# Adding product tiles together on VectorE and GpSimd before a sum over partitions, in a pairwise-interaction tower on one core

### What is the reference?

```python
e = jnp.stack([tbl_0[ids[:, 0]], ..., tbl_39[ids[:, 39]]], axis=1)
p = e[:, rowidx]
q = e[:, colidx]
z = jnp.einsum('bie,fie,bif->bi', p, param, q)
h = jnp.concatenate([z, dense_ctx], axis=1)
h = jnp.maximum(h @ W_top1 + b_top1, 0.0)
h = jnp.maximum(h @ W_top2 + b_top2, 0.0)
y = h @ W_top3
```

### What does the change do?

In quarters 2 to 4 the six rounds of quads 1 to 3 (jobs below 32) are added by VectorE, in one addition of 128x2048 numbers each, ahead of the products of jobs 13, 16, 19, 22, 28 and 31; four of the six had a DMA before, two (rounds at jobs 12 and 26) were not added. In quads 4 to 6 of the same quarters GpSimd adds every third round (at jobs 40, 54, 66, 80 and 92), which was not added before. GpSimd's addition of a round is split: its first half comes after the second job of the round, its second half after the last. Quarter 1, and the thirds behind job 98, stay as they were. The weights have four slots for three, the output row lies in `h2` and no longer in a tile of its own, and the load of the layers' weights is moved from job 18 to job 72 of quarter 1.

```diff
@@ -55,7 +55,7 @@
 END = QUARTERS * JOBS
 CHUNK = 5
 CHUNKS = JOBS // CHUNK
-W_SLOTS = 3
+W_SLOTS = 4
 NAT_SLOTS = 7
 Q_SLOTS = 6
 U_SLOTS = 3
@@ -143,21 +143,27 @@
     first, jobs, _ = ROUNDS[r]
     if jobs != 4 or t == 0 and first < START[6] or t == QUARTERS - 1 and first >= JOBS - 13:
         return None
+    if t > 0 and first < START[4]:
+        return "vector"
     i = [m for m in range(len(ROUNDS)) if ROUNDS[m][1] == 4].index(r)
     if i % 3 == 2:
-        return "pool" if t == QUARTERS - 1 and first > START[7] - 3 else None
+        return "pool" if t == QUARTERS - 1 or t > 0 and first < START[7] else None
     return "dma"
 ROUND_END = {(t, jobs[-1]): r for (t, r), jobs in ROUND_JOBS.items() if len(jobs) == 4}
-FOLD_DMA, FOLD_POOL = {}, {}
+HALF_END = {(t, jobs[1]): r for (t, r), jobs in ROUND_JOBS.items() if len(jobs) == 4}
+FOLD_DMA, FOLD_POOL, FOLD_VECTOR = {}, {}, {}
 for _t, _n in sorted(ROUND_END):
     _r = ROUND_END[_t, _n]
     if added_by(_t, _r) == "dma":
         FOLD_DMA[_t, _r] = len(FOLD_DMA)
     elif added_by(_t, _r) == "pool":
         FOLD_POOL[_t, _r] = len(FOLD_POOL)
+    elif added_by(_t, _r) == "vector":
+        FOLD_VECTOR[_t, _r] = len(FOLD_VECTOR)
 def place_products():
@@ -213,6 +219,20 @@
     return (t + 1) * JOBS + (13, 19, 25, 31)[m] + 3 * part
+def place_vector_additions():
+    pieces = [h1_position(0, m, part) - JOBS for m in range(H1 // P) for part in range(2)]
+    out = {}
+    for t, r in FOLD_VECTOR:
+        at = min(n for n in pieces if n > ROUND_JOBS[t, r][-1] and (t, n) not in out)
+        out[t, at] = r
+    return out
+VECTOR_ADDS = place_vector_additions()
 def h2_position(t, m):
     return (t + 1) * JOBS + 44 + 5 * m
@@ -243,13 +263,14 @@
         z_t = sb("z_t", [P, KT, QB])
         h1 = sb("h1", [P, H1 // P, QB])
         h2 = sb("h2", [P, H2 // P, QB])
-        y_row = sb("y_row", [1, QB])
         w1_sb = sb("w1_sb", [P, KT, H1])
         w2_sb = sb("w2_sb", [P, H1 // P, H2])
         w3_sb = sb("w3_sb", [P, H2 // P])
         b1_sb = sb("b1_sb", [P, H1 // P])
         b2_sb = sb("b2_sb", [P, H2 // P])
         ident = sb("ident", [P, P])
+        y_row = h2[0:1, 0, :]
         two = sb("two", [P, 62])
         four = sb("four", [P, 60])
@@ -272,6 +293,7 @@
         prod_ready = sem("prod_ready")
         folded = [sem(f"folded_{s}") for s in range(FOLD_SEMS)]
         pool_folded = sem("pool_folded")
+        vector_folded = sem("vector_folded")
         summed = sem("summed")
         z_copied = sem("z_copied")
         tail_ready = sem("tail_ready")
@@ -368,7 +390,7 @@
             for j in range(END):
                 for t, p in pairs_at[j]:
                     spread_pair(t, p)
-                if j == START[3]:
+                if j == START[6]:
                     sp.dma_start(w1_sb[:], w1).then_inc(mlp_weights_loaded, DMA)
                     sp.dma_start(w2_sb[:], w2).then_inc(mlp_weights_loaded, DMA)
                     sp.dma_start(w3_sb[:], w3).then_inc(mlp_weights_loaded, DMA)
@@ -393,6 +415,12 @@
                     in_offset=bass.IndirectOffsetOnAxis(ap=ids_sb[:, t, col:col + 1], axis=0),
                 ).then_inc(gathered[g % NAT_SLOTS], DMA)
+            def add_pair(fold, k):
+                low, high = (t * JOBS + m for m in ROUND_JOBS[fold][2 * k:2 * k + 2])
+                pool.wait_ge(prod_ready, high + 1)
+                return nc.gpsimd.tensor_tensor(prod[:, PROD_SLOT[low], :, :], prod[:, PROD_SLOT[low], :, :],
+                                               prod[:, PROD_SLOT[high], :, :], ALU.add)
             pool.wait_ge(ids_loaded, DMA)
             for j in range(END):
                 for t, p, n in gathers_at[j]:
@@ -400,18 +428,18 @@
                         pool.wait_ge(ids_rest_loaded, DMA)
                     gather(t, p, n)
                 t, n = divmod(j, JOBS)
+                fold = t, HALF_END.get((t, n))
+                if fold in FOLD_POOL:
+                    add_pair(fold, 0)
                 fold = t, ROUND_END.get((t, n))
-                if fold in FOLD_DMA or fold in FOLD_POOL:
+                if fold in FOLD_POOL:
+                    add_pair(fold, 1).then_inc(pool_folded, 1)
+                elif fold in FOLD_DMA:
                     pool.wait_ge(prod_ready, j + 1)
                     low, high = (PROD_SLOT[t * JOBS + m] for m in ROUND_JOBS[fold][:2])
-                if fold in FOLD_DMA:
                     nc.gpsimd.dma_start(prod[:, low:low + 2, :, :], prod[:, high:high + 2, :, :], accum_op=ALU.add
                                         ).then_inc(folded[FOLD_DMA[fold] % FOLD_SEMS], DMA)
-                elif fold in FOLD_POOL:
-                    for k in range(2):
-                        add = nc.gpsimd.tensor_tensor(prod[:, low + k, :, :], prod[:, low + k, :, :],
-                                                      prod[:, high + k, :, :], ALU.add)
-                    add.then_inc(pool_folded, 1)
         @block.scalar
         def _(act):
@@ -433,15 +461,16 @@
             def relu_h2(t, m):
                 act.wait_ge(x_ready, x_number["h2", t, m] + 1)
+                if m == 0 and t > 0:
+                    act.wait_ge(y_stored, t * DMA)
                 nc.scalar.activation(h2[:, m, :], x_ps[:], ACT.Relu, bias=b2_sb[:, m:m + 1]).then_inc(x_taken, 1)
             def copy_y(t):
                 act.wait_ge(x_ready, x_number["y", t, 0] + 1)
-                if t > 0:
-                    act.wait_ge(y_stored, t * DMA)
-                nc.scalar.activation(y_row[:], x_ps[0:1, :], ACT.Copy).then_inc(x_taken, 1)
+                nc.scalar.activation(y_row, x_ps[0:1, :], ACT.Copy).then_inc(x_taken, 1)
                 act.wait_ge(x_taken, x_number["y", t, 0] + 1)
-                act.dma_start(out[:, t * QB:t * QB + QB], y_row[:]).then_inc(y_stored, DMA)
+                act.dma_start(out[:, t * QB:t * QB + QB], y_row).then_inc(y_stored, DMA)
             def copy_z(t, b):
                 act.wait_ge(summed, t * NB + b + 1)
@@ -475,15 +504,15 @@
                 act.wait_ge(tail_ready, m + 1)
                 nc.scalar.activation(h1[:, m, :], u_banks[:, m, :], ACT.Relu, bias=b1_sb[:, m:m + 1]
                                      ).then_inc(tail_taken, 1)
+            act.wait_ge(y_stored, (QUARTERS - 1) * DMA)
             for m in range(H2 // P):
                 act.wait_ge(tail_ready, H1 // P + m + 1)
                 nc.scalar.activation(h2[:, m, :], u_banks[:, 4 + m, :], ACT.Relu, bias=b2_sb[:, m:m + 1]
                                      ).then_inc(tail_taken, 1)
             act.wait_ge(tail_ready, H1 // P + H2 // P + 1)
-            act.wait_ge(y_stored, (QUARTERS - 1) * DMA)
-            nc.scalar.activation(y_row[:], x_ps[0:1, :], ACT.Copy).then_inc(y_copied, 1)
+            nc.scalar.activation(y_row, x_ps[0:1, :], ACT.Copy).then_inc(y_copied, 1)
             act.wait_ge(y_copied, 1)
-            act.dma_start(out[:, (QUARTERS - 1) * QB:], y_row[:]).then_inc(y_stored, DMA)
+            act.dma_start(out[:, (QUARTERS - 1) * QB:], y_row).then_inc(y_stored, DMA)
             act.wait_ge(y_stored, QUARTERS * DMA)
         @block.vector
@@ -491,6 +520,12 @@
             sums_done = 0
             for j in range(END):
                 t, n = divmod(j, JOBS)
+                if (t, n) in VECTOR_ADDS:
+                    fold = t, VECTOR_ADDS[t, n]
+                    low, high = (PROD_SLOT[t * JOBS + m] for m in ROUND_JOBS[fold][:2])
+                    dve.wait_ge(prod_ready, t * JOBS + ROUND_JOBS[fold][-1] + 1)
+                    nc.vector.tensor_tensor(prod[:, low:low + 2, :, :], prod[:, low:low + 2, :, :],
+                                            prod[:, high:high + 2, :, :], ALU.add).then_inc(vector_folded, 1)
                 if PROD_BEFORE[j] is not None:
                     at, m = divmod(PROD_BEFORE[j], JOBS)
@@ -562,6 +597,8 @@
                         pe.wait_ge(folded[i % FOLD_SEMS], (i // FOLD_SEMS + 1) * DMA)
                     elif (t, r) in FOLD_POOL:
                         pe.wait_ge(pool_folded, FOLD_POOL[t, r] + 1)
+                    elif (t, r) in FOLD_VECTOR:
+                        pe.wait_ge(vector_folded, FOLD_VECTOR[t, r] + 1)
                 z_block = PLACES[lo][0]
                 if (lo == 0 or PLACES[lo - 1][0] != z_block) and t * KT + z_block > 0:
                     pe.wait_ge(z_copied, t * KT + z_block)
```

### Where does the old version spend its time?

How to read it: one execution, slowest core, us unless ns; L and a number is a source line. 1 busy time by engine, 2 the same in 40 slices (tenths; PEclk the granted TensorE clock), 3 DMA queues, 4 the chain that set the end, 5 groups by cost and what they waited for, 6 DMA issues and landing times.

```text
span 1271.8 us, 15044 instructions
## 1 busy us (share of the span) xinstructions
PE 1215.7 (96%) x6016; PEld 427.9 (34%) x6016; DVE 934.5 (73%) x840; ACT 84.6 (7%) x137; POOL 758.4 (60%) x767
## 2 busy tenths in 40 slices
PE   1579999999999999999999999999999999999999
PEld 0233333333333333333333333333333333333333
DVE  0357788888855688899874678898884568899970
ACT  0000000000110000000010000000010000000001
POOL 6777766677643567777753357777763355774420
PEclk9889999999999999999999999999999999999999
DMA  3243369998954879998975579999995477998840
GB/s 85 72 154 84 90 150 209 221 205 193 214 130 102 176 174 212 218 208 189 220 181 123 127 151 213 212 209 205 199 211 124 109 175 167 214 198 202 188 106 0
DMA packets 74684, 210.56 MB, mean 166 GB/s; under 512 B 20020, under 2 KB 20404, under 8 KB 60536
## 3 DMA queue, kind: packets, MB, share of 16 engines
q0 software_dynamic: 36176, 135.31, 54.6%
q1 hardware_dynamic: 38304, 74.15, 18.3%
q10 hardware_dynamic: 136, 0.14, 0.0%
HBM read 76.35 MB, written 0.01 MB: 60 GB/s over the span
## 4 chain that ended last, share of the span: by engine, by line
PE 85%; POOL 6%; DMA 4%; issue 2%; DVE 2%; SPq 0%; ACT 0%; DVEq 0%; POOLq 0%
PE u L551 49%; PE z_ps L577 19%; PE x_ps L588 6%; POOL nat L391 6%; PE x_ps L530 3%; PE u L546 3%; DMA w_sb<-in_w_chunks 2%; PE u L588 2%; DVE prod L507 2%; PE x_ps L594 2%; DMA prod<-prod 1%; PE u L553 1%; DMA nat<-in_tbl,ids_sb 1%; PE u L645 1%; PE x_ps L600 0%
## 5 line engine op out<-in xcount | busy, mean ns | idle before, releaser
L507 DVE TENSOR_TENSOR prod<-u,emb_t 128x1024 f32<-128x1024 f32 x720 | 834.6, 1217 | 223.0 <-PE u L553 216.3
L551 PE MATMUL u<-q_sb,w_sb 64*128 64x512 f32 x1520 | 736.8, 614 | 9.9 <-ACT q_sb L428 6.9
L553 PE MATMUL u<-q_sb,w_sb 64*128 64x512 f32 x1520 | 737.4, 614 | 0.0
L391 POOL DMA_INDIRECT nat<-in_tbl,ids_sb x640 | 619.7, 968 | 197.1 <-issue 193.7
L551 PEld LDWEIGHTS u<-q_sb,w_sb 64*128 64x128 f32 x1520 | 261.6, 188 | 422.8 <-issue 253.4
L577 PE MATMUL z_ps<-prod,four 128*32 128x512 f32 x1952 | 272.1, 600 | 2.6 <-DVE prod L518 1.5
L553 PEld LDWEIGHTS u<-q_sb,w_sb 64*128 64x128 f32 x1520 | 261.4, 188 | 0.0
L408 POOL DMA_DIRECT2D prod<-prod x109 | 105.9, 972 | 243.3 <-DVE prod L507 224.1
L577 PEld LDWEIGHTS z_ps<-prod,four 128*32 128x32 f32 x1952 | 52.7, 108 | 171.4 <-issue 101.6
L530 PE MATMUL x_ps<-ident,nat 128*128 128x128 f32 x320 | 54.8, 296 | 41.4 <-DMA nat<-in_tbl,ids_sb 41.4
L428 ACT ACTIVATE q_sb<-x_ps 128x512 f32<-128x512 f32 x80 | 47.9, 598 | 637.5 <-PE x_ps L530 615.2
(11 more groups left out here) (24 smaller groups left out, 136.7 us busy)
## 6 DMA issues: line engine op xcount, KB each, us to landing
prod<-prod POOLq DMA_DIRECT2D x109, 1024.0 KB, 8.3
w_sb<-in_w_chunks SPq DMA_DIRECT2D x160, 320.0 KB
emb_t<-q_sb SPq DMA_DIRECT2D x288, 64.0 KB
nat<-in_tbl,ids_sb POOLq DMA_INDIRECT x640
w_sb<-in_w SPq DMA_DIRECT2D x1, 1792.0 KB, 7.8
w_sb<-in_w SPq DMA_DIRECT2D x1, 512.0 KB, 8.1
ids_sb<-in_ids SPq DMA_DIRECT2D x1, 240.0 KB, 4.8
z_t<-in_dense_t ACTq DMA_DIRECT2D x4, 32.0 KB, 1.9
```

The source lines that it names most:

```text
L391: nc.gpsimd.indirect_dma_start(out=nat[:, g % NAT_SLOTS, b, f, :], out_offset=None, in_=tables[2 * p + f], in_offset=bass.IndirectOffsetOn ...
L507: nc.vector.tensor_tensor(prod[:, slot, :, :], u[:, j % U_SLOTS, :, :], emb_t[:, g, half:half + 1, :].to_broadcast([P, 2, QB]), ALU.mult). ...
L551: nc.tensor.matmul(u[:, j % U_SLOTS, 0, :], w[0:E, :], q_sb[0:E, q_slot(t, p), :], start=True, stop=True)
L553: nc.tensor.matmul(u[:, j % U_SLOTS, 1, :], w[E:P, :], q_sb[E:P, q_slot(t, p), :], start=True, stop=True).then_inc(u_ready, 1)
```

### What were the times without the change?

| | before |
|---|---|
| median of 3 runs | 1275.23 us (1274.71 to 1276.0) |
| profiled execution, its own time | 1273.62 us |
| span of the profile | 1271.8 us |
| TensorE busy (PE) | 1215.7 us, 96% |
| VectorE busy (DVE) | 934.5 us, 73% |
| GpSimd busy (POOL) | 758.4 us, 60% |
| software DMA queue (gathers and accumulating DMAs) | 135.31 MB, 54.6% of 16 engines |
| granted TensorE clock, mean | 0.993 |

### Did it help?

The edit cost 0.9% of the run time.

The changed kernel takes 1286.95 us (median of 4 runs, 1285.16 to 1289.82) against 1275.62 us for the kernel before, timed beside it: ratio 1.009, 95% interval 1.007 to 1.0111. It is about 11 us slower. The profiled execution has a span of 1285.2 us for 1271.8 us, 13.4 us more.

A forecast was written before the change was run, and what follows sets the result against it. The prediction took TensorE to bound the kernel where the change acts. From 1275.2 us it took 17.9 for saved passes, added 19.8 for waits and 2 for quarter 4: about 1279 us, range 1260 to 1290.

The forecast's parts named there:

- The cause: GpSimd falls behind where gathers run back to back in quarters 2 to 4; TensorE waits for late accumulating DMAs.
- The saved passes: On TensorE, 21 sums, seven rounds in each of three quarters, lose their second pass: 0.85 us each, 17.9 us in all.
- VectorE's additions: VectorE's additions, estimated at 2.4 us each, should hide beside first-layer pieces, of which the shortest gives 2.77 us.
- GpSimd's additions: On GpSimd, adding a round costs 2 x 2.358 = 4.7 us.
- The early additions: GpSimd's rounds at jobs 40 and 54 fall beside layer work and find it idle.
- The lag: GpSimd, given 14.1 us of additions between jobs 62 and 101, falls about 12 us behind.
- the idle time of 5.4 us: GpSimd's waits for products by job 101, subtracted from the 14.1 us of additions: 3.03 us by job 75, about 2.4 more.
- The 3.4 us for four shorter sums: Between jobs 62 and 101, four sums are shorter, which puts GpSimd 3.4 us further behind.
- The price of the lag: Of about 12 us lag, what exceeds the 5.5 us slack, 6.6 us, becomes TensorE's wait for late accumulating DMAs.
- a slack of 5.5 us: Time between the landing of the DMA for jobs 76 to 79, 488.5 us, and its sum's start, 493.97 us.
- The quarter 4 term: In quarter 4 more GpSimd additions follow at job 106 while gathers still run: 2 to 3 us more lost.
- Slots and load: The weight slots and the moved load of the layers' weights should give under 1 us.

### Why the sum named the right cause and came out 8 us short

**The cause.** The prediction said that GpSimd would fall behind where gathers run back to back, that the accumulating DMAs behind its additions would then be issued late, and that TensorE would wait for them by more than the shorter sums save. This is what happened. With GpSimd's nine additions at jobs 66, 80 and 92 of quarters 2 to 4 (the late additions) taken out, the changed kernel took 1261.64 us instead of 1286.95; with those nine alone on the kernel before it took 1288.8, for the 1275.1 us of that kernel; and with every addition kept but 30 of the 640 gathers left out it took 1258.16. In quarter 2 of the changed kernel the DMA of the round at job 84 was issued 10.2 us after the last product of its round, for 0.4 us before the change. What costs is neither the additions as such nor the gathers as such, but both in the list of one in-order engine in front of DMA issues that have a deadline.

**The saved passes.** The prediction took 0.85 us for each of 21 sums, 17.9 us. The products behind each shortened sum come 0.85 us earlier, until the first wait: right.

**VectorE's additions.** It took 2.4 us for one, an estimate from two products, and said that they hide beside the first layer's pieces of 2.77 us. They took 2.29 us, VectorE sat idle for 0.1 us in front of all 18 together, and the products behind them were not late: right.

**GpSimd's additions.** It took 4.7 us for a round. They took 2 x 2.409 = 4.8 us: right. The Trainium skill, page "GPSIMD Engine Reference", section "3.1 Elementwise — side-by-side cycle accounting", gives an addition of 2048 fp32 numbers as 4497 ns on GpSimd and 2293 ns on VectorE. By that page both terms would have been priced nearly as they came; this case's 2.290 us on VectorE agrees, and its 4.8 us in two halves is a little above the page's single one.

**The early additions.** It said that those at jobs 40 and 54 find GpSimd idle. Without the late ones, the products of quarter 2 stayed 2.5 us ahead of the kernel before from job 79 to its end, with 0.6 us of waits for accumulating DMAs in the whole kernel: right in effect. They were not without a trace: the DMA of the round at job 58 was issued 1.5 us late, where it had been 0.3 us.

**The lag.** It said that GpSimd would be about 12 us behind by job 101. In quarter 2 of the changed kernel the DMA of the round at jobs 98 to 101 was issued 6.3 us late, behind a TensorE that had itself lost about 6 us by then (waits of 1.72 and 2.90 us, and 1.3 us after the second one), so some 12 us: right. Of its terms, the idle time of 5.4 us was nearly right: the profile before has 6.1 us of waits for products up to job 101.

```profile
POOL prod L408 <- DVE prod L507: 6.1, 3, 3.0
```

The 3.4 us for four shorter sums came out by luck. Only three (at jobs 70, 82 and 96) lie between jobs 62 and 101, 2.6 us; the fourth is at job 108. The missing 0.8 us came from the fourth weight slot, which took away a wait of TensorE at job 75.

**The price of the lag: the term that was mis-sized.** It took what the lag has beyond a slack of 5.5 us as the whole price: 6.6 us of waits in quarters 2 and 3, 2 us more in quarter 4, 21.8 us in all. The next table has what the late additions cost by the product times with and without them, with 0.85 us put back for each of their passes, and what of it the traces show (us).

| | quarter 2 | quarter 3 | quarter 4 | all |
|---|---|---|---|---|
| predicted waits | 6.6 | 6.6 | 8.6 | 21.8 |
| waits in front of sums | 6.8 | 7.4 | 12.4 | 26.6 |
| lost behind a wait, at half clock | 1.7 | 1.8 | 1.6 | 5.1 |
| cost of the late additions | 8.9 | 9.6 | 13.8 | 32.3 |

By the medians the cost is 33.0 us. The waits of quarters 2 and 3 came within 1 us of the prediction. What the prediction had at nothing is the third row: a wait of TensorE could cost more than itself, as the granted clock was at half behind it. The other shortfall is in the waits of quarter 4. The windows view of the profile after (busy us of each engine, PEclk, DMA share, GB/s), in three stretches right behind waits:

```profile
506.00:509.00 3.00, 3.00 (x14) 1.14 (x8) 0.04 (x1) 0.00 (x0) 2.83 (x3) 0.50 1.03 238
810.00:813.00 3.00, 3.00 (x10) 1.26 (x8) 1.23 (x1) 0.00 (x0) 2.84 (x2) 0.50 1.03 238
1151.00:1154.00 3.00, 2.71 (x10) 0.74 (x12) 0.00 (x0) 0.00 (x0) 0.52 (x1) 0.51 1.01 228
```

Each such stretch lasted 3.4 us at 1.2 instead of 2.4 GHz. The profile of the kernel before has no half-speed stretch between 94 us and its end. Waits and clock together make 31.7 us; 0.6 us of the waits is there without the late additions too, so 31.1 of the 32.3 us have a place.

**The quarter 4 term.** It gave quarter 4 about 2 us of waits more than the others. It was 5 to 6 us more: there GpSimd's old additions, from job 106 on, met the lag of the new ones. The DMA of the round at job 110 was issued 12.3 us late there, for 7.0 us in quarter 2 and 5.2 us in quarter 4 of the kernel before.

**Slots and load.** It gave them under 1 us. Alone they brought 2.1 us by the medians (1272.97 for 1275.1 us) and 0.7 us by the profiles: the waits for weights, 2.9 us by the product times, are gone, and quarter 1 takes 2.2 us back. The moved load seems to be no gain, though no run has it without the fourth slot: the product of job 24 in quarter 1 came 4 us earlier, and TensorE then reached the pair at job 47 before its gathers had been issued. The timeline after shows the last of them, and TensorE's wait:

```profile
122.22 0.94 POOL L413 DMA_INDIRECT nat<-in_tbl,ids_sb  x1 [0.30 <-issue]
...
125.04 1.11 PE L565 MATMUL x_ps<-ident,nat 128*128 128x128 f32 x4 [4.28 <-DMA nat<-in_tbl,ids_sb]
126.08 1.22 PE L586 MATMUL u<-q_sb,w_sb 64*128 64x512 f32 x1
```

TensorE waited 4.28 us, its clock was at half from 123.6 to 130.5 us, and the product of job 48 came 2.5 us later than before.

**The sum with the measured terms.** 1275.1 - 17.9 for the passes + 32.3 for the late additions - 2.1 for slots and load = 1287.4 us, beside 1286.95 measured. As the 32.3 us is itself a difference between the profiles with and without the late additions, the check of the other terms is the kernel without these: 1275.1 - 10.2 - 2.1 = 1262.8 us, beside 1261.64 measured. The time that the prediction gave, 1279 us, is short because the late additions were priced at 21.8 us.

**What stays open.** The nine additions cost 21.4 us on the kernel before and 33.0 us inside the change. Inside the change the DMA of the round at job 84 was issued 10.2 us late in quarter 2, and with the nine additions alone 6.7 us. The 3.5 us between them are what the traces show on the way: GpSimd enters the stretch 1.2 us later (1.5 for 0.3 us at the round of job 58), one sum more is short (0.85 us), and the fourth weight slot takes away a wait of TensorE of 1.5 us at job 75. There are also three half-speed stretches in quarters 2 to 4 for one. No run separates these. The DMA that the sum at job 100 of quarter 2 waited for landed 9.5 us after its issue, where the prediction took 8.3 us; the 8.3 us is a median, and the 14 landings in the trace before range from 7.7 to 10.0 us, with no run on what sets them. The Trainium skill, page "DMA: Bandwidth & Descriptors", section "Anatomy of one DMA — SWDGE (gpsimd) path", fits 2.0 us plus the bytes at 436 GB/s to a DMA issued by GpSimd, an estimate of 4.4 us for 1024 KB; the trace has 8.3 us for these accumulating ones, and the measurement decides.

### What carries over to other kernels?

An in-order engine that looks 60% busy may have no room in the stretch where work is to be added: count its list there, with the 0.30 us behind every gather, against the time that the pace-setting engine takes for the same stretch. Work put in front of a DMA issue must be held against the slack of that DMA's reader, and a shorter critical path uses up the same slack from the other side: here nine additions that saved 0.85 us each cost 3.7 us each. Parts of a change are best timed apart, as here VectorE's additions and the early ones on GpSimd, with the weight slots and the moved load, made the kernel 1.0% faster, and the late ones, alone, 1.2% slower. And a wait on the engine that sets the pace can cost more than its own length: look at the granted clock behind it.

### What was not expected of the hardware?

Three waits in front of sums, of 2.90, 2.29 and 2.72 us, came with stretches of 3.4 us in which TensorE's granted clock was 0.50, from 505.9, 809.7 and 1151.0 us of the profile after. The products behind them came 1.7, 1.8 and 1.6 us later than the waits account for. Two waits in other runs had such a stretch too: the one of 2.59 us in quarter 4 with 30 gathers left out (1128.7 to 1132.1 us), and one of 2.67 us with the nine late additions alone on the kernel before (524.6 to 528.0 us). Not every wait of this length had one: none followed those of 2.22, 2.21 and 2.58 us at 797, 1118 and 1132 us of the profile after, nor one of 2.84 us, the longest of its profile, at 830 us with the nine additions alone. So a short wait on an engine that is otherwise always busy was at times about 1.7 us dearer than the waits view says, and its length alone didn't tell which.
